# Splitting every second store of a cross-attention kernel into 112 lines, twice seven lines and two single lines

## The chip, the cores and the metric

One core of one Trainium2 chip runs the kernel. The metric is the device time of one execution in microseconds (us); lower is better.

## The reference

For each of 64 batches, 512 rows of 512 features attend over a context of 77 rows; the result is added to the input. The kernel gets x and the context (`ctx_1024`) and returns x plus the attended context, all in float32.

```python
scores = jnp.einsum('brd,bfd->brf', H_real, H_fake)
weights = jax.nn.softmax(scores, axis=-1)
context = jnp.einsum('brf,bfd->brd', weights, H_fake)
return H_real + context
```

## The kernel before

The host transposes x and the context, so that a batch is one block of 128 lines (the partitions of SBUF), each with 2048 floats of x and 308 of the context, padded to 2368 floats (9472 bytes). The output of a batch is 128 lines of 2048 floats (8192 bytes); the host turns it back.

There are ten slots in SBUF (`UNROLL`), and batch b lives in slot b % 10. A batch is loaded with one transfer (L156; the very first in five parts, L159 and L162), its x is changed in place, and the slot is stored with one transfer (L177). Only the last two batches are stored in four chunks each (L168).

All transfers are issued by SP, in the order of `step` (L170). In step t SP waits until the four chunks of batch t - 2 are added, issues its store (L177), then waits until the store of batch t - 5 has landed (L181; the semaphore `stored` of the slot counts 16 for one store) and issues the load of batch t + 5 into that slot (L182). The first ten loads are issued at the start without a wait. So up to ten batches are under way, and the load of the last batch, 63, is issued in step 58, behind the store of batch 56.

On the other engines the work on a batch is spread over three steps. TensorE (PE) makes the scores of batch t (64 matmuls, L263), transposes the probabilities of batch t - 1 (L283) and the context of t - 1 (L273), and multiplies them for batch t - 2 (L296, 8 matmuls). ScalarE exponentiates (L349) and copies from PSUM, VectorE finds the maxima (L402), inverts the sums (L410), subtracts for the low halves (L382) and adds the result to x in place (L377), GpSimd normalises (L220) and arranges the context. The scores of a batch wait for its load (`x_loaded`), the adds for the context matmuls, and the store for the adds.

At the end SP waits for all stores of every slot.

Of the kernel before, what the change touches and what calls it, by code (L numbers as in the profile page):

```python
# [41 lines left out]
P = 128  # L42
UNROLL = 10
# [3 lines left out]
DMA = 16  # L47
WARM = 12
KEYS = 77
LINE = 64  # L50

class Batch:
# [10 lines left out]

def cross_attention(nc, xcT, outT):
    B, _, T, C, _ = outT.shape
    K, W = KEYS, xcT.shape[2]
    R = T * P
# [9 lines left out]
    with ExitStack() as stack:  # L78
# [6 lines left out]
        def semaphore(name):  # L85
            return stack.enter_context(nc.semaphore(name))
# [3 lines left out]
        x_sb = [slot[:, 0:T * R].rearrange("p (t c r) -> p t c r", t=T, c=C) for slot in xc_sb]  # L90
# [22 lines left out]
        stored = [semaphore(f"stored{s}") for s in range(UNROLL)]  # L113
# [26 lines left out]
        def steps(engine, step, end, peel=PEEL, rounds=ROUNDS):  # L140

            for t in range(peel):
                step(0, t)
            with engine.Fori(0, rounds) as i:
                for u in range(UNROLL):
                    step(i, peel + u)
            for t in range(peel + rounds * UNROLL, end):
                step(0, t)

        block = stack.enter_context(nc.Block())  # L150

        @block.sync
        def _(sp):
            def load(b):
                if b.offset > 0:
                    sp.dma_start(xc_sb[b.slot][:], xcT[b.index]).then_inc(x_loaded[b.slot], DMA)  # L156
                    return

                sp.dma_start(xc_sb[0][:, T * R:W], xcT[0, :, T * R:W]).then_inc(first_ctx_loaded, DMA)  # L159
                for t in range(T):  # L160
                    rows = slice(t * R, t * R + R)
                    sp.dma_start(xc_sb[0][:, rows], xcT[0, :, rows]).then_inc(first_loaded[t] if t else x_loaded[0], DMA)  # L162

            def store_by_chunk(b):

                for c in range(C):
                    sp.wait_ge(chunk_added, b.index * C + c + 1)
                    sp.dma_start(outT[b.index, :, :, c], x_sb[b.slot][:, :, c]).then_inc(stored[b.slot], DMA)  # L168

            def step(i, t):  # L170
                if t >= B:
                    store_by_chunk(Batch(i, t - 2))
                elif t >= 2:
                    b = Batch(i, t - 2)

                    sp.wait_ge(chunk_added, b.index * C + C)
                    sp.dma_start(outT[b.index], x_sb[b.slot][:]).then_inc(stored[b.slot], DMA)  # L177
                if UNROLL <= t + AHEAD < B:
                    b = Batch(i, t + AHEAD)

                    sp.wait_ge(stored[b.slot], b.round * DMA)  # L181
                    load(b)  # L182

            for t in range(UNROLL):
                load(Batch(0, t))

            steps(sp, step, peel=PEEL + UNROLL, rounds=ROUNDS - 2, end=B + 2)

            for s in range(UNROLL):
                by_chunk = s in ((B - 2) % UNROLL, (B - 1) % UNROLL)  # L190
                stores = len(range(s, B, UNROLL)) + (C - 1 if by_chunk else 0)
                sp.wait_ge(stored[s], stores * DMA)

        @block.gpsimd
        def _(pool):
# [276 lines left out]
```

## Time and profile before

| what | us |
|---|---|
| median of 3 runs | 368.07 (365.75 to 368.25) |
| the profiled execution, its own time | 367.38 |
| the span in the profile, first to last instruction | 365.5 |
| PE busy | 342.9 (94% of the span) |
| VectorE, ScalarE, GpSimd busy | 277.5, 267.7, 116.6 |
| transfers of queue q1 | 144.71 MB, 95.7% of 16 engines' span |

The engines' busy times are unions over the whole span, PE's with pipelined matmuls. A transfer runs on several of the 16 DMA engines, and the DMA rows are means over all sixteen: a share of 0.06 means that one of them is at work the whole time, or all of them for a sixteenth of it. Landing is when the last part of a transfer is in.

### The profile page before, as it was taken

How to read it: one execution, taken by the hardware profiler on the slowest of the kernel's cores; microseconds unless marked ns; L12 is line 12 of the kernel's file. 1: busy time of each engine (PE TensorE's matmuls, PEld its weight loads, DVE VectorE, ACT ScalarE, POOL GpSimd, SP SyncE). 2: the span in 40 equal slices, each digit the busy share in tenths (PEclk: the TensorE clock that was granted, in tenths of full speed). 3: DMA queues.
4: the chain of work that ended last, by engine and by line, in shares of the span. 5: the costliest groups of instructions: out<-in, count | busy, mean ns of one | idle time of the engine just before them, and what ended most of it. 6: DMA issues, size and time to landing. Idle time of an engine off the chain costs nothing.

```text
span 365.5 us, 13706 instructions
## 1 busy us (share of the span) xinstructions
PE 342.9 (94%) x5132; PEld 296.2 (81%) x5132; DVE 277.5 (76%) x519; ACT 267.7 (73%) x833; POOL 116.6 (32%) x262
## 2 busy tenths in 40 slices
PE   8799999999999999999999999999999999999953
PEld 6688888888888888888888878778787787887842
DVE  2388888888888888888888787777877878778655
ACT  1787778777887788778877776876867768668650
POOL 1332333323332333233323323323233133232310
PEclk9999999999999999999999999999999999999987
DMA  7999999999999999999999999999999999995547
GB/s 259 425 426 418 421 420 423 426 425 428 426 428 425 428 426 427 428 427 427 427 429 425 424 429 425 426 428 425 426 426 420 410 410 400 402 400 212 238 158 206
DMA packets 22959, 144.91 MB, mean 396 GB/s; under 512 B 2208, under 2 KB 6432, under 8 KB 6944
## 3 DMA queue, kind: packets, MB, share of 16 engines
q1 hardware_dynamic: 22944, 144.71, 95.7%
q8 instruction: 9, 0.15, 0.2%
q14 instruction: 6, 0.05, 0.0%
HBM read 77.59 MB, written 67.11 MB: 396 GB/s over the span
## 4 chain that ended last, share of the span: by engine, by line
PE 52%; DMA 39%; ACT 3%; issue 3%; DVE 1%; SPq 1%; ACTq 0%
PE scores L263 23%; DMA xc_sb<-xcT 23%; PE context L296 18%; DMA outT<-xc_sb 16%; PE pT_ps L283 6%; PE ctx_ps L273 4%; ACT exps L349 2%; DVE xc_sb L377 1%; ACT pT L319 1%; SPq L162 0%; DVE pT L382 0%; SPq L177 0%; SPq L159 0%; DVE inv_sum L410 0%; SPq L156 0%
## 5 line engine op out<-in xcount | busy, mean ns | idle before, releaser
L319 ACT ACTIVATE pT<-pT_ps 96x512 fp32r<-96x512 f32 (+2 forms) x192 | 113.3, 590 | 78.4 <-PE pT_ps L283 76.1
L377 DVE TENSOR_TENSOR xc_sb<-context,xc_sb 128x512 f32<-128x512 f32 x256 | 164.9, 685 | 0.6 <-PE context L296 0.3
L263 PE MATMUL scores<-xc_sb 128*64 128x77 f32 x4096 | 152.3, 231 | 10.6 <-DMA xc_sb<-xcT 10.6
L263 PEld LDWEIGHTS scores<-xc_sb 128*64 128x64 f32 x4096 | 142.3, 136 | 23.5 <-DMA xc_sb<-xcT 16.9
L220 POOL TENSOR_TENSOR probs<-exps,inv_sum 128x308 f32<-128x308 f32 (+1 forms) x128 | 73.4, 596 | 232.1 <-DVE inv_sum L410 136.2
L296 PE MATMUL context<-pT,ctx 128*128 128x512 f32 x512 | 137.4, 411 | 5.0 <-issue 2.7
L296 PEld LDWEIGHTS context<-pT,ctx 128*128 128x128 f32 x512 | 93.5, 193 | 22.7 <-issue 5.4
L349 ACT ACTIVATE exps<-scores,neg_max 128x77 f32<-128x77 f32 x256 | 78.1, 317 | 7.3 <-DVE neg_max L402 7.3
L402 DVE TENSOR_REDUCE neg_max<-scores 128x4 f32<-128x308 f32 x64 | 30.6, 478 | 68.4 <-PE scores L263 68.4
L319 ACT ACTIVATE ctx<-ctx_ps 128x512 fp32r<-128x512 f32 (+1 forms) x128 | 75.6, 591 | 2.3
L349 ACT ACTIVATION_READ_ACCUMULATOR exps<-scores,neg_max 128x1 f32 x256 | 51.4, 201 | 0.0
L382 DVE TENSOR_TENSOR pT<-pT_ps,pT 77x512 fp32r<-77x512 f32 x64 | 43.4, 678 | 6.1 <-ACT pT L319 6.1
L382 DVE TENSOR_TENSOR ctx<-ctx_ps,ctx 77x512 fp32r<-77x512 f32 x64 | 43.3, 677 | 0.1
L283 PE MATMUL pT_ps<-identity,probs 128*128 128x128 f32 x256 | 41.9, 286 | 0.3 <-DVE pT L382 0.3
L273 PEld LDWEIGHTS ctx_ps<-identity,ctx_cols 128*128 128x128 f32 x256 | 31.8, 140 | 9.4 <-issue 0.9
L273 PE MATMUL ctx_ps<-identity,ctx_cols 128*128 128x128 f32 x256 | 38.7, 273 | 0.7 <-DVE ctx L382 0.7
L283 PEld LDWEIGHTS pT_ps<-identity,probs 128*128 128x128 f32 x256 | 26.9, 141 | 6.1 <-issue 0.4
L205 POOL COPY ctx_cols<-xc_sb 128x308 f32<-128x308 f32 x64 | 28.4, 444 | 1.6 <-DMA xc_sb<-xcT 1.6
L206 POOL COPY ctx_cols<-xc_sb 128x180 f32<-128x180 f32 x64 | 21.6, 337 | 0.0
L410 DVE RECIPROCAL inv_sum<-row_sum 128x4 f32<-128x4 f32 x64 | 11.4, 178 | 7.6 <-ACT exps L349 2.7
L245 PE MATMUL context<-ones 128*128 128x512 f32 x12 | 5.0, 595 | 1.5 <-DVE ones L368 1.5
L245 PEld LDWEIGHTS context<-ones 128*128 128x128 f32 x12 | 3.7, 315 | 2.4 <-DVE ones L368 1.5
(11 smaller groups left out, 3.9 us busy)
## 6 DMA issues: line engine op xcount, KB each, us to landing
xc_sb<-xcT SPq DMA_DIRECT2D x63, 1184.0 KB, 18.0
outT<-xc_sb SPq DMA_DIRECT2D x62, 1024.0 KB, 15.4
outT<-xc_sb SPq DMA_DIRECT2D x8, 256.0 KB, 3.2
xc_sb<-xcT SPq DMA_DIRECT2D x4, 256.0 KB, 4.5
xc_sb<-xcT SPq DMA_DIRECT2D x1, 160.0 KB, 2.3
```

The costliest lines, as they stand in the source:

```text
L205: nc.gpsimd.tensor_copy(cols[:, :, 0:K], source[:])
L206: nc.gpsimd.tensor_copy(cols[:, :, K:K + Z], source[:, :, Q:K]).then_inc(ctx_cols_ready, 1)
L220: last = nc.gpsimd.tensor_tensor(probs[b.parity][:, :, cols], source, scale.to_broadcast(list(source.shape)), ALU.mult)
L263: last = nc.tensor.matmul(tiles(scores[b.parity])[h, t, :], x_sb[b.slot][:, t, c, h], ctxT_sb[b.slot][:, c, :], start=(c == 0), stop=(c == ...
L273: last = nc.tensor.transpose(ctx_ps[:, c * P:(c + 1) * P], ctx_cols[b.parity][:, c, :], identity[:])
L283: last = nc.tensor.transpose(pT_ps[:, t * P:(t + 1) * P], probs[b.parity][:, t, :], identity[:])
L296: last = nc.tensor.matmul(context[c][:], ctx[b.parity][n][:, c * P:(c + 1) * P], pT[b.parity][n][:], start=(n == 0), stop=(n == 1))
L319: return nc.scalar.activation(out, in_, ACT.Copy)
L349: last = nc.scalar.activation(exps[s][:, r, :], tiles(scores[s])[:, r, :], ACT.Exp, bias=neg_max[s][:, r:r + 1], accum_out=row_sum[s][:, r ...
L377: nc.vector.tensor_tensor(x, context[c][:].rearrange("p (t r) -> p t r", t=T), x, ALU.add).then_inc(chunk_added, 1)
L382: return nc.vector.tensor_tensor(out, value, high.bitcast(F32), ALU.subtract)
L402: nc.vector.tensor_reduce(neg_max[b.parity][:], tiles(scores[b.parity]), AX.X, ALU.max, negate=True).then_inc(neg_max_ready, 1)
```

## The change

Every second store, that of an even slot, is no longer one transfer of 128 lines but five: lines 0 to 111, lines 112 to 118, lines 119 to 125, line 126 and line 127, the last two each cut into sixteen pieces of 512 bytes. They are issued by SP one behind the other where the one store was issued. The stores of odd slots stay whole, and the last two batches are still stored by chunk. The semaphore of an even slot rises by 5 x 16 for a store, and the waits before a load and at the end count accordingly. The loads and all computation stay as they are.

```diff
--- before.py
+++ after.py
@@ -48,6 +48,7 @@
 WARM = 12
 KEYS = 77
 LINE = 64
+SHARE = 7
 
 
 class Batch:
@@ -149,6 +150,11 @@
 
         block = stack.enter_context(nc.Block())
 
+        BULK = P - 2 * SHARE - 2
+
+        def stores_of(slot):
+            return 1 if slot % 2 else 5
+
         @block.sync
         def _(sp):
             def load(b):
@@ -161,6 +167,18 @@
                     rows = slice(t * R, t * R + R)
                     sp.dma_start(xc_sb[0][:, rows], xcT[0, :, rows]).then_inc(first_loaded[t] if t else x_loaded[0], DMA)
 
+            def store(b):
+                out, x = outT[b.index], x_sb[b.slot]
+                if b.slot % 2:
+                    sp.dma_start(out, x[:]).then_inc(stored[b.slot], DMA)
+                    return
+
+
+                for lines in (slice(0, BULK), slice(BULK, BULK + SHARE), slice(BULK + SHARE, P - 2)):
+                    sp.dma_start(out[lines], x[lines]).then_inc(stored[b.slot], DMA)
+                for line in (slice(P - 2, P - 1), slice(P - 1, P)):
+                    sp.dma_start(out[line], x[line], max_dma_last_dim=R).then_inc(stored[b.slot], DMA)
+
             def store_by_chunk(b):
 
                 for c in range(C):
@@ -174,11 +192,11 @@
                     b = Batch(i, t - 2)
 
                     sp.wait_ge(chunk_added, b.index * C + C)
-                    sp.dma_start(outT[b.index], x_sb[b.slot][:]).then_inc(stored[b.slot], DMA)
+                    store(b)
                 if UNROLL <= t + AHEAD < B:
                     b = Batch(i, t + AHEAD)
 
-                    sp.wait_ge(stored[b.slot], b.round * DMA)
+                    sp.wait_ge(stored[b.slot], b.round * stores_of(b.slot) * DMA)
                     load(b)
 
             for t in range(UNROLL):
@@ -188,8 +206,8 @@
 
             for s in range(UNROLL):
                 by_chunk = s in ((B - 2) % UNROLL, (B - 1) % UNROLL)
-                stores = len(range(s, B, UNROLL)) + (C - 1 if by_chunk else 0)
-                sp.wait_ge(stored[s], stores * DMA)
+                whole = len(range(s, B, UNROLL)) - by_chunk
+                sp.wait_ge(stored[s], (whole * stores_of(s) + by_chunk * C) * DMA)
 
         @block.gpsimd
         def _(pool):
```

## Rows read from the trace of the kernel before

**Rows 1.** The page's slices: 40 equal parts of the span, 9.1 us each

```profile
PE   8799999999999999999999999999999999999953
PEclk9999999999999999999999999999999999999987
DMA  7999999999999999999999999999999999995547
GB/s 259 425 426 418 421 420 423 426 425 428 426 428 425 428 426 427 428 427 427 427 429 425 424 429 425 426 428 425 426 426 420 410 410 400 402 400 212 238 158 206
```

**Rows 2.** The chain that ended last, in time: start us, us, what

```profile
20.34 2.31 PE scores L263 x64
25.53 2.31 PE scores L263 x64
...
181.33 2.31 PE scores L263 x64
...
207.45 2.38 PE scores L263 x64
...
297.89 2.38 PE scores L263 x64
...
304.14 19.09 DMA outT<-xc_sb
323.25 19.67 DMA xc_sb<-xcT
342.96 2.38 PE scores L263 x64
```

**Rows 3.** PE's timeline near the end: start us, us, instruction, idle time before

```profile
337.34 2.38 PE L263 MATMUL scores<-xc_sb 128*64 128x77 f32 x64 [0.35 <-DMA xc_sb<-xcT]
...
342.96 2.38 PE L263 MATMUL scores<-xc_sb 128*64 128x77 f32 x64 [0.36 <-DMA xc_sb<-xcT]
```

**Rows 4.** SP's own waits: who for whom, us in total, times, longest

```profile
SPq L177 <- DVE xc_sb L377: 244.9, 62, 12.8
SPq L156 <- DMA outT<-xc_sb: 37.4, 23, 1.9
```

**Rows 5.** Lines L177, L156, L162: issues (ns min/median/max), time to landing

```profile
L177 SPq DMA_DIRECT2D outT<-xc_sb x62: 332/338/353, 21.3 to 352.2; - x62
...
DMA to landing us min/median/max: 4.0/15.4/19.1
...
L156 SPq DMA_DIRECT2D xc_sb<-xcT x63: 339/350/897, 3.1 to 323.2; - x63
...
DMA to landing us min/median/max: 7.4/18.0/26.2
...
L162 SPq DMA_DIRECT2D xc_sb<-xcT x4: 417/432/432, 1.2 to 2.6; - x4
```

**Rows 6.** Windows: us, busy by engine, then PEclk, DMA share and GB/s

```profile
120.00:180.00 60.00, 60.00 (x929) 52.52 (x926) 49.35 (x92) 47.69 (x149) 20.57 (x46) 1.00 1.01 427
290.00:325.00 35.00, 32.74 (x487) 28.16 (x486) 27.05 (x51) 26.13 (x86) 10.87 (x24) 1.00 1.01 405
337.40:338.60 1.20, 1.20 (x36) 1.20 (x38) 1.15 (x2) 1.16 (x3) 1.15 (x3) 1.00 0.07 27
342.80:344.20 1.40, 1.24 (x36) 1.24 (x38) 1.36 (x3) 1.36 (x3) 1.13 (x3) 1.00 0.06 23
...
360.80:364.60 3.80, 0.10 (x1) 0.00 (x0) 0.70 (x2) 0.00 (x0) 0.00 (x0) 0.94 0.96 276
```

## The prediction

> **What bounds the kernel now.** I read the page's slices first [rows 1]. The busy row of PE is full almost throughout, but so is the DMA row, and the GB/s row stands at 420 to 429 until the 30th slice, then falls to 400 to 410 for six slices while the DMA row still shows nines. The reader is to see that two things are full at once, and that something changes late.
>
> The chain that ended last tells which counts when [rows 2]. Up to 181.33 it is PE alone: one batch's scores follow the last at (181.33 - 20.34) / 31 = 5.19 us. From 207.45 on, the chain runs store, load, scores, store, load, scores, and PE's timeline has two neighbouring scores 342.96 - 337.34 = 5.62 us apart, each after a wait for a load [rows 3]. So 342.96 - 207.45 = 135.5 us are 24 batches of 5.65 us. The scores at 342.96 are those of the last batch, 63, so those at 181.33 are of batch 34 (five steps before 207.45). Had PE kept its pace, batch 63 would have started at 181.33 + 29 x 5.19 = 331.9. So transfers cost this kernel 11 us, and the tail behind 342.96 (22.5 us to the end of the span) is work of PE, ACT and DVE that starts when the last load is in.
>
> Which transfers? SP's waits say that a load waits for the store that frees its slot, 23 times, and not long each time [rows 4]; but a load then needs 18.0 us to land and a store 15.4 (medians, [rows 5]). At the pace of [rows 6], 427 GB/s, a batch's 1184 + 1024 KB (2.26 MB) would need 5.30 us, not 5.65; in 290:325 the mean is 405. Sixteen equal engines would thus be idle 6% of the time, which is one engine's share. The next two windows show that it is indeed one engine. In 337.40:338.60 and 342.80:344.20 all but the last of the outstanding work is done, and the DMA share is 0.07 and 0.06, that is 1/16: a single engine is still moving lines, at 23 to 27 GB/s, while fifteen wait. A transfer counts as landed when its slowest engine is done, so **one late engine** sets the 5.65 us.
>
> How late, and in what? One engine's pace is 427 / 16 = 26.7 GB/s: 0.307 us for a store's line of 8192 B, 0.355 for a load's of 9472. An engine has eight lines of each. If the late engine loads like the others, 5.65 - 8 x 0.355 = 2.81 us are left for its eight lines of a store, 0.350 us each; the 23 GB/s in 342.80:344.20 gives 0.356 for the same. I take 0.350. That its loads are not the slow part is the 27 GB/s of the other window.
>
> **The change part by part.** *The lines.* Only batches in even slots are split. Up to the last load (issued in step 58, behind the store of batch 56) 57 stores go out, 29 of them even. Per even store, an engine's eight lines become seven of the 112, plus whatever it gets of the twice seven, plus two pieces of 512 B. Pieces of that size are seen in the last stores: 276 GB/s [rows 6] is 17.3 GB/s an engine, 0.030 us a piece, 0.06 for two.
>
> How seven lines are dealt out, no row shows. The bounds are: both sevens to the same seven engines (these have 9 lines and two pieces, the other nine have 7), or to fourteen different ones (8 and 7). I take the first, since it is the dearer and nothing in the rows makes one transfer start where the last ended. The Trainium skill, "DMA: Bandwidth & Descriptors", section on why a DMA increments its semaphore by 16, says that such a queue uses the lowest-numbered engines, as many as divide the line count: by it both sevens go to engines 0 to 6, which no run here shows yet. The same page, in "Latency and other measured facts", names engines 7 and 15 as usually the slow ones; by that the late one would be among the relieved. The rows show one late engine, not which.
>
> If the late engine is one of the nine: 8 x 0.350 = 2.80 us become 7 x 0.350 + 0.06 = 2.51, 0.29 less, 29 times: 8.4 us. Its last load would land at 342.9 - 8.4 = 334.5.
>
> The seven loaded engines: 8 x 0.307 = 2.46 become 9 x 0.307 + 0.06 = 2.82, 0.37 more, 29 times: 10.6 us. Where do they stand now? Each has 64 loads and 57 stores up to the last load: 64 x 8 x 9472 + 57 x 8 x 8192 = 8.59 MB, 321.7 us at 26.7 GB/s. The first slice lost 9.1 x (1 - 259/427) = 3.6 us and the next ones some 0.6 [rows 1], so they could be done at 326 and now wait for the late engine. With the change: 336.6. That is a mean over them and the last load needs the slowest; I add 1 us, an estimate: 337.6. So the seven become the last, the late engine (334.5) and PE (331.9) are both ahead, and the last load lands 342.9 - 337.6 = 5.3 us earlier. The nine others get lighter and gain nothing.
>
> *The issues.* Four more per even step. Four issues in a row stand 0.42 to 0.43 us each [rows 5], so the load behind an even store is issued some 1.8 us later. SP waits 244.9 us for the adds over 62 steps [rows 4], so it stays in step, and the load then lies in a queue 18 us deep: nothing. Were the queues empty, it would cost 1.8 us in every second batch. A store now counts 80 instead of 16, no further wait.
>
> *The tail.* The split stores of slots 6, 8 and 0 lie behind the last load; the chunked stores of the last two batches are unchanged. 22.5 us stay.
>
> **Sum.** The profiled execution took 367.4 us (span 365.5), 0.7 under the median. 367.4 - 5.3 = 362.1; from the median, 362.8.
>
> **Rivals.**
> 1. *Neighbouring lines get in each other's way (slower).* In a 128-line store every engine has its own lines and all run at 26.7 GB/s. In the sevens, seven engines read seven lines that lie side by side, and in the single lines sixteen read one line. If, say, four engines that read four neighbouring lines share what one engine has now, a share takes 4 x 0.307 instead of 0.307, and the two shares cost up to 1.84 us more per even store, 54 us in all (411). For it: no row shows such a transfer at full pace. Against it: the engines are apart in time, so few meet. From 5.3 / 29 = 0.18 us per even store it eats the gain, from 0.31 it makes the kernel slower by 1%; at 0.9, half the most, it gives 384. The Trainium skill, "SBUF — State Buffer", section "Door 1: The DMA port swizzle", says that four neighbouring partitions share one port and that a port's pace is about one engine's; by it the sevens would fall under this rival wherever their engines meet.
> 2. *The late engine is among the seven.* Then its even stores go from 2.80 to 9 x 0.350 + 0.06 = 3.21, 0.41 more, 29 times 11.9 us: 380.0. By count it is 7 in 16.
> 3. *The sevens go to fourteen engines.* Then the loaded ones have 8 lines and two pieces, 326 + 29 x 0.06 + 1 = 328.7, and the late engine remains last at 334.5: 8.4 us, 359.7. PE's 331.9 would be the floor, 357.1.
>
> **How the numbers follow.** The forecast (late engine relieved, no meeting) 0.40. Rival 3 0.05. Rival 1 0.35: 0.15 where it only takes the gain, 0.20 beyond. Rival 2 0.20, half of what the count gives, a judgement: an engine that is alone in being late seems likelier at an end of the row than anywhere. One per cent is 3.7 us, about what a measurement of this kernel can tell from no change. Faster by over 1%: 0.40 + 0.05 = 0.45; within 1%: 0.15; slower: 0.20 + 0.20 = 0.40. The likeliest case alone lies in 360 to 364.5. The range goes from 358 (between rival 3 and PE's floor) to 384 (rival 2, and rival 1 up to half of its most); beyond are the worst of rival 1 and the floor, under 2 in 10.
>
> **What would show it.** Right: PE alone on the chain well past 181 us, scores of the last batch at 337 to 338, a GB/s row without the fall to 400, and just behind the last load several engines at work instead of one (a share near 7/16 for a moment). Rival 1: packets of the split stores longer than 0.307 us, and a period over 5.65 although the late engine has less. Rival 2: a share of 1/16 behind the last load for longer than now, and landings of more than 20 us. Rival 3: the share of 1/16 again, with an earlier last load. The SP timeline should show five issues in an even step, 2.1 us together. The prediction is wrong at its root if the late engine's lines take their slowness along to the engines that get them.

## The result, and the profile after

| | median us | from to |
|---|---|---|
| before | 367.73 | 365.75 to 368.25 (4 runs) |
| changed | 397.32 | 394.45 to 402.12 (4 runs) |

The ratio is 1.080, with an interval of 1.075 to 1.084: some 30 us slower, where 5.3 us faster was forecast. The profiled execution took 394.45 us, its span 392.7. Executions that took over 1.5% longer than the fastest of their kernel, for a reason that no run shows (one of the four of the changed kernel, up to two of the four of some variants, four of the seven with 112, 15 and 1 lines), count as slow, and the times of the experiments below are medians and ranges of the fast ones alone.

The page of the changed kernel, slices of 9.8 us, its counts of packets, and its chain by engine and line:

```profile
PE   8899999999988998998988878789878879988863
...
DMA  8999999999999999999999999999999999997538
GB/s 277 426 420 394 311 382 409 410 406 416 414 418 415 399 417 408 405 375 388 408 391 393 396 371 369 348 360 357 315 409 367 385 377 377 389 379 291 188 145 257
DMA packets 23456, 144.92 MB, mean 369 GB/s; under 512 B 2704, under 2 KB 6928, under 8 KB 7440
...
DMA 63%; PE 23%; ACT 4%; SPq 3%; issue 3%; DVE 2%; ACTq 0%
```

Against [rows 1], the GB/s row dips to 311 in the fifth slice already and then stands between 315 and 418, where it was 418 to 429 for thirty slices. The DMA row still shows nines: the engines are not idle, they move less. The chain is mostly made of transfers (63%).

The chain in time (start us, us, what):

```profile
59.72 1.86 PE context L314 x8
62.01 2.31 PE scores L281 x64
...
68.60 19.51 DMA xc_sb<-xcT
88.16 2.38 PE scores L281 x64
...
279.22 22.43 DMA outT<-xc_sb
301.83 22.03 DMA xc_sb<-xcT
323.90 2.38 PE scores L281 x64
...
330.16 19.44 DMA outT<-xc_sb
349.61 21.68 DMA xc_sb<-xcT
371.33 2.38 PE scores L281 x64
```

Before, PE alone carried the chain to 181.33 and the last batch's scores stood at 342.96 [rows 2]; now the first transfer enters it at 68.60 and the last scores stand at 371.33. The tail behind them is 392.7 - 371.3 = 21.4 us (22.5 before). So the loss, 28 us, lies wholly ahead of the last load.

PE's timeline near the end (start us, us, instruction, idle time before):

```profile
347.15 2.38 PE L281 MATMUL scores<-xc_sb 128*64 128x77 f32 x64 [1.22 <-DMA xc_sb<-xcT]
...
359.25 2.38 PE L281 MATMUL scores<-xc_sb 128*64 128x77 f32 x64 [1.52 <-DMA xc_sb<-xcT]
...
371.33 0.89 PE L281 MATMUL scores<-xc_sb 128*64 128x77 f32 x20 [1.52 <-DMA xc_sb<-xcT]
```

Two batches, one with a split store and one with a whole one, take 12.1 us here, 6.05 each, against the 5.62 of [rows 3].

SP's timeline of one even step and its waits (who for whom, us in total, times, longest):

```profile
335.54 1.08 SPq L178 DMA_DIRECT2D outT<-xc_sb  x3
336.66 0.55 SPq L180 DMA_DIRECT2D outT<-xc_sb  x2
337.85 0.36 SPq L162 DMA_DIRECT2D xc_sb<-xcT  x1
```

```profile
SPq L178 <- DVE xc_sb L395: 99.7, 31, 13.2
SPq L173 <- DVE xc_sb L395: 71.9, 29, 5.9
SPq L162 <- DMA outT<-xc_sb: 47.5, 28, 3.6
```

The five issues take 336.66 + 0.55 - 335.54 = 1.67 us, and SP still waits 171.6 us for the adds (244.9 in [rows 4]): the issues are hidden. Waits of a load for its slot's store grew only from 37.4 to 47.5 us. What got longer is the transfers, as the page's issues show (KB each, median us to landing), with the four small ones of an even store:

```profile
xc_sb<-xcT SPq DMA_DIRECT2D x63, 1184.0 KB, 20.2
outT<-xc_sb SPq DMA_DIRECT2D x31, 1024.0 KB, 19.4
outT<-xc_sb SPq DMA_DIRECT2D x31, 896.0 KB
outT<-xc_sb SPq DMA_DIRECT2D x62, 56.0 KB
...
outT<-xc_sb SPq DMA_DIRECT2D x62, 8.0 KB
```

Whole stores, which were not touched, land after 19.4 us (15.4 in [rows 5]), loads after 20.2 (18.0).

**The single lines were not cut.** The page of before counts 22959 packets, 2208 of them under 512 B and 6432 under 2 KB. Now there are 497 more in all, 496 more under 512 B, and the number between 512 B and 2 KB is the same, 6928 - 2704 = 6432 - 2208 = 4224. The Trainium skill, "DMA: Bandwidth & Descriptors", section on why a DMA increments its semaphore by 16, says that such a queue uses the lowest-numbered engines, the largest number up to 16 that divides the count of lines; the numbers of engines agree. By it the first engine gets both sevens' first lines and both single lines.

The trace does not name a packet's engine, but an engine's next packet starts within some 5 ns of the end of its last, so packets can be strung together. In these strings the engine that lands last agrees with this: of the split store issued at 346.93 it reports five parts, at 367.22, 367.53, 367.85, 368.16 and 368.50, 0.31 us apart. It moves 7 + 1 + 1 + 1 + 1 = 11 lines at the ordinary pace where it had 8. By the working of the prediction that is 0.92 us more, 29 times: 326 + 26.7 + 1 = 353.7 for the last load, a time of 378. The other 17.6 us up to 371.3 are not in any engine's count of lines. The last load's sixteen parts show the same: before, fifteen landed at 328.1 to 331.2 us and one at 342.9; now fourteen landed by 358.7, one at 364.7 and this engine's at 371.3. So the others alone are 22 us later than all were before.

### The profile page after: what moved, and what is told of

Read it like the earlier page. It is cut to its first block, busy times and chain, and to the rows that moved or that the text cites. A ratio compares the mean times of both kernels' runs of the same rounds, so it can differ in the third digit from the quotient of the medians.

```text
span 392.7 us, 13998 instructions
## 1 busy us (share of the span) xinstructions
PE 344.3 (88%) x5132; PEld 296.2 (75%) x5132; DVE 277.5 (71%) x519; ACT 268.1 (68%) x833; POOL 116.8 (30%) x262
## 2 busy tenths in 40 slices
DMA packets 23456, 144.92 MB, mean 369 GB/s; under 512 B 2704, under 2 KB 6928, under 8 KB 7440
## 4 chain that ended last, share of the span: by engine, by line
DMA 63%; PE 23%; ACT 4%; SPq 3%; issue 3%; DVE 2%; ACTq 0%
DMA xc_sb<-xcT 39%; DMA outT<-xc_sb 24%; PE scores L281 12%; PE context L314 7%; PE pT_ps L301 3%; ACT exps L367 3%; SPq L178 2%; DVE xc_sb L395 2%; PE ctx_ps L291 1%; ACT pT L337 1%; SPq L168 0%; SPq L180 0%; DVE pT L400 0%; ACTq L79 0%; DVE inv_sum L428 0%
## 5 line engine op out<-in xcount | busy, mean ns | idle before, releaser
L314 PE MATMUL context<-pT,ctx 128*128 128x512 f32 x512 | 135.9, 408 | 5.0 <-DVE pT L400 2.7
L314 PEld LDWEIGHTS context<-pT,ctx 128*128 128x128 f32 x512 | 92.2, 190 | 22.8 <-issue 5.4
L301 PEld LDWEIGHTS pT_ps<-identity,probs 128*128 128x128 f32 x256 | 27.1, 142 | 6.0 <-issue 0.6
## 6 DMA issues: line engine op xcount, KB each, us to landing
xc_sb<-xcT SPq DMA_DIRECT2D x63, 1184.0 KB, 20.2
outT<-xc_sb SPq DMA_DIRECT2D x31, 1024.0 KB, 19.4
```

Source lines behind the costliest of these rows:

```text
L301: last = nc.tensor.transpose(pT_ps[:, t * P:(t + 1) * P], probs[b.parity][:, t, :], identity[:])
L314: last = nc.tensor.matmul(context[c][:], ctx[b.parity][n][:, c * P:(c + 1) * P], pT[b.parity][n][:], start=(n == 0), stop=(n == 1))
```

## The experiments

The theories were then: (a) the late engine is among the seven, (b) the first engine has eleven lines, (c) lines of split stores hinder each other. Rivals for each are in the expectations. The edits are against the changed kernel, and of most only the main lines are shown: the lines that they replace and the count of the semaphore, which follows the number of transfers, are left out. Stores that an edit does not touch are whole, as in the kernel before, which took 366.9 to 367.2 us beside them.

**112 and 16 lines.** Every engine has eight lines as before.

```diff
-                for lines in (slice(0, BULK), slice(BULK, BULK + SHARE), slice(BULK + SHARE, P - 2)):
+                for lines in (slice(0, 112), slice(112, 128)):
-                for line in (slice(P - 2, P - 1), slice(P - 1, P)):
```

> Even stores as two transfers, 112 lines and 16 lines, nothing else changed: every engine has eight lines again. Theory 'count' (the time follows the lines of the fullest engine and nothing else): the late engine is the bound as before, 365 to 369 us, and behind the last load one engine alone is at work. Theory 'neighbours' (112 lines in sevens, and few lines side by side, are read more slowly than 128 in the usual order): the late engine's even stores grow too, by 0.3 us or more, so 377 to 395 us, and the GB/s in the middle of the run falls under 427 while the DMA share stays at 1.

373.33 us, ratio 1.020 (1.015 to 1.024). So 6 us are lost with no engine's count changed. The GB/s row has the dip in the fifth slice too, and the windows (120 to 180, 190 to 260, 260 to 330 us; the last two numbers are the DMA share and GB/s) are a little under the 427 of [rows 6]:

```profile
GB/s 258 426 423 417 344 408 422 424 410 420 418 421 415 411 413 422 414 414 427 421 414 415 406 422 414 405 425 418 395 395 414 409 368 403 404 404 327 235 189 221
```

```profile
120.00:180.00 60.00, 59.39 (x931) 51.97 (x928) 48.63 (x92) 47.06 (x145) 20.86 (x47) 1.00 1.01 416
190.00:260.00 70.00, 64.44 (x987) 55.70 (x984) 52.23 (x98) 50.06 (x156) 22.09 (x49) 1.00 1.01 415
260.00:330.00 70.00, 63.68 (x964) 54.88 (x964) 52.22 (x98) 50.59 (x158) 21.81 (x48) 1.00 1.00 397
```

**Without the single lines.**

```diff
-                for line in (slice(P - 2, P - 1), slice(P - 1, P)):
-                    sp.dma_start(out[line], x[line], max_dma_last_dim=R).then_inc(stored[b.slot], DMA)
```

> The changed kernel without the transfers of lines 126 and 127, which stay unwritten in even slots: the fullest engines have 9 lines of an even store, where theory 'count' says that one engine of the changed kernel has 11, because the two single lines went out whole and by one engine. Count: last load at 326 + 29 x 0.31 + 1 = 336, so 360 to 362 us. Neighbours: 29 x 0.64 = 18.6 us more (what the last engine of the changed kernel has beyond its three extra lines), 376 to 381 us. If the single lines cost nothing: about 394 us as the changed kernel.

388.48 us, ratio 1.062 (1.057 to 1.067). The single lines are worth 9 of the 30 us; 15 us come with the two sevens, over the 112 and 16 lines, of which 29 x 0.35 = 10.2 us are what the count gives if the late engine gets a ninth line. And the late engine shows where it stands. These are its packets at three even stores: durations in ns of its last lines, S where it reports a part, L a load's line:

```
371 375 S 374 S 346 S L
371 371 S 369 S 346 S L
375 352 380 S 369 S 365 S L
```

The engine whose store lines take 0.35 to 0.38 us here has a line of each seven. **It is one of the seven.**

**112, 15 and 1 lines.**

```diff
+                for lines in (slice(0, 112), slice(112, 127), slice(127, 128)):
```

> Even stores as 112 lines, 15 lines and one line: by count one engine has 9 lines, fourteen have 8, one has 7. Count, with the late engine the one that has 7: its last load lands at 334.5, the engine with 9 at 336, so 360 to 362 us. Count, with the late engine among those with 8: as before, 366 to 368 us; with it the one of 9: 377 us. Neighbours: at least 375 us whichever it is.

369.34 us (368.68 to 371.14), ratio 1.005 (1.001 to 1.010). No gain: by the count the late engine keeps eight lines.

**The single lines really in sixteen pieces.** Each line goes in two transfers of sixteen pieces of 256 B, one piece for each engine.

```diff
+                for n in (P - 2, P - 1):
+                    for half in (slice(0, H), slice(H, P)):
+                        sp.dma_start(flat_out[n:n + 1, :, half], flat_x[n:n + 1, :, half]).then_inc(stored[b.slot], DMA)
```

> The changed kernel with each of the two single lines really in pieces over sixteen engines: two transfers of 16 pieces of 256 bytes for each line, seven transfers per even store. With the late engine among the seven it has 9 lines and four pieces: last load at 342.9 + 29 x 0.45 = 356, so 380 us (the second rival of the prediction); with 8 to 10 us more, as the run without the single lines had beyond its count, 388 to 390. With the late engine relieved: 360 to 364.

393.67 us (392.85 to 395.01), ratio 1.071 (1.067 to 1.075). The packets are there this time:

```profile
GB/s 271 429 422 394 267 382 404 407 418 403 417 413 413 378 424 359 416 366 381 415 358 369 354 358 362 329 424 379 406 394 367 408 266 399 411 390 385 220 171 214
DMA packets 27300, 144.93 MB, mean 369 GB/s; under 512 B 6610, under 2 KB 10834, under 8 KB 11346
```

But only 3 us come back. That the lines went whole is a mistake in the reading of the change, and not what makes most of the loss: in pieces the single lines still cost 5 us over the run without them.

**A staircase: 112, 6, 4, 3, 2 and 1 lines.**

```diff
+                for lines in (slice(0, 112), slice(112, 118), slice(118, 122), slice(122, 125), slice(125, 127), slice(127, 128)):
```

> Even stores as 112, 6, 4, 3, 2 and 1 lines. If each transfer of n lines goes to the first n engines, the number of landings that an engine has in an even store tells which it is: 6 for the first, then 5, 4, 3, 2, 2, and 1 for all others. The late engine is told by its odd stores, 2.8 us from landing to landing against 2.45. Theory 'late engine among the seven': it shows 2 to 6 landings. Theory 'late engine relieved': 1. The first engine has 12 lines: by count its last load lands at 326 + 29 x 4 x 0.31 + 1 = 363, so 387 us; a late first engine 395 us or more.

400.97 us, ratio 1.092 (1.089 to 1.096), the slowest of all. In its packets the slow engine reports two parts of an even store (361 371 380 S 351 S L), of the 112 and of the six lines alone: so, if a transfer of k lines uses the first k engines, it is the fifth or sixth. The Trainium skill, "DMA: Bandwidth & Descriptors", section "Latency and other measured facts", names engines 7 and 15 as usually slower than the others, and ties this, as a best guess, to transfers that GpSimd issues; here SP issues all. By those numbers it would have one part to report of the split store. The trace shows otherwise, here and in the run without single lines.

**Four transfers of 32 lines, side by side or every fourth line.** Every engine has two lines of each.

```diff
+                for lines in (slice(0, 32), slice(32, 64), slice(64, 96), slice(96, 128)):
```

```diff
+                for n in range(4):
+                    lines = slice(n, P, 4)
```

> Even stores as four transfers of 32 neighbouring lines; every engine has eight lines. Count: the late engine is the bound as before, 366 to 369 us. Neighbours: lines that lie side by side are read more slowly when several engines read them at once, so 371 to 400 us, and GB/s in 120:180 falls under 420 (427 before) at a DMA share of 1.

> Even stores as four transfers of every fourth line (32 lines each, 4 apart); as many transfers and lines an engine as the run with neighbouring lines. Count: 366 to 369 us, the same as that run. Neighbours: 366 to 369 us and 424 GB/s or more in 120:180, clearly under that run. If the number of transfers costs by itself, both are slower alike.

Side by side 376.84 us, ratio 1.029 (1.023 to 1.034); every fourth line 370.54, ratio 1.011 (1.007 to 1.015). The counts and the number of transfers are equal, so 6 us come from which lines go together. They go together in SBUF and in the output alike, so on which side they hinder each other is not shown. The GB/s rows, first of the neighbouring lines, then of every fourth:

```profile
GB/s 259 423 425 412 310 382 406 404 423 424 425 424 422 423 424 420 422 417 418 411 405 366 417 405 401 413 409 386 414 402 366 394 404 421 402 395 393 262 235 215
```

```profile
GB/s 248 425 426 418 422 378 422 424 424 426 426 425 426 427 424 426 421 419 423 427 427 426 424 427 424 426 423 409 391 394 391 383 390 423 391 402 353 177 181 245
```

The dip to 310 in the fifth slice is that of the changed kernel; every fourth line has one slice of 378, and otherwise holds 418 to 427 up to the 27th slice. The Trainium skill, "SBUF — State Buffer", section "Door 1: The DMA port swizzle", says that four neighbouring partitions share a port; the direction agrees, but no run here shows the port itself.

**Without the sevens** (112 lines and two single ones), and **sevens of every second line** (and no single lines).

```diff
+                for lines in (slice(0, 112), slice(126, 127), slice(127, 128)):
```

```diff
+                for lines in (slice(0, 112), slice(112, 126, 2), slice(113, 126, 2)):
```

> The changed kernel without the two transfers of seven lines, which stay unwritten in even slots: 112 lines and two single lines. Theory 'late engine among the seven': it now has 7 lines, its last load lands at 342.9 - 29 x 0.35 = 332.8; the engine with both single lines has 9, last load at 337, so 361 us, and up to 368 with what splitting cost the run of 112 + 16 lines (6 us). Theory 'single lines': still 385 us or more, as these are all there.

> As the run without the single lines (388.5 us), but the seven lines of a transfer are every second one of lines 112 to 125 and not neighbours: lines and engines are the same. Count with the late engine among the seven: 378 us for both. Neighbours: this run is nearer to that count than the other, 380 to 385 us. If it stays at 388 the sevens' neighbourhood is not what costs the 10 us over the count.

Without the sevens 372.11 and 372.76 us, although fifteen engines have fewer lines than before and only the first has nine: 4 us over the 368 that the count and the split's 6 us give, and no run says why. Sevens of every second line: 385.39, ratio 1.053 (1.049 to 1.057), 3 us under the run without single lines. That the lines of a seven lie side by side, the place that the prediction's first rival named, is worth 3 us only.

**Relieving the late engine less often.** Only slots 0 and 5 are split, into 112 lines and four times four lines that lie four apart; or by columns, with the last 1 KB of all lines in two transfers of its own.

```diff
+                if b.slot % 5:
+                for lines in (slice(0, 112), slice(112, P, 4), slice(113, P, 4), slice(114, P, 4), slice(115, P, 4)):
```

```diff
+                if b.slot % 5:
+                for lines, cols in ((slice(0, P), slice(0, cut)), (slice(0, P - 4), slice(cut, T * R)), (slice(P - 4, P), slice(cut, T * R))):
```

> Only slots 0 and 5 are split, as 112 lines and four transfers of four lines that lie four apart, so that the first four engines take 11 lines and all others 7; 12 such stores go out up to the last load. With the late engine the fifth or sixth: its last load lands at 342.9 - 12 x 0.35 = 338.7, that of the four at 327 + 12 x 0.92 = 338, so 363 us (0.99 of before); with stalls of 0.3 us a split store 366. With the late engine among the first four: 342.9 + 12 x 1.05 = 355.5, 380 us.

> Only slots 0 and 5 are split, and by columns: 128 lines without their last 1 KB, then that 1 KB of lines 0 to 123 and of lines 124 to 127, which by count go to the first four engines. The late engine is relieved of 8 KB in such a store, the four have 24 KB more, as in the run with 11 and 7 lines: 338.7 and 338, so 363 us. The long part keeps the order of a whole store, so if the order of the 112 lines is what stalls, this run is the faster of the two by 2 us or more; if the pieces of 1 KB are slow (0.06 us against 0.04), the slower.

375.51 us, ratio 1.024 (1.020 to 1.028), and 370.64, ratio 1.013 (1.009 to 1.016). Both miss the 363 by far: even where only every fifth store is split, it costs more than the relief gives.

**What stalls: the 112 lines alone, two halves, and two eights.**

```diff
+                for lines in (slice(0, 112),):
```

```diff
+                for lines in (slice(0, 64), slice(64, 128)):
```

```diff
+                for n in range(2):
+                    lines = slice(n, P, 2)
```

```diff
+                for lines in (slice(0, 112), slice(112, 120), slice(120, 128)):
```

> Even stores are the 112 lines alone; lines 112 to 127 of every even slot's output are left out. Every engine then has 7 lines instead of 8, the late one too, so by the count of lines the late engine is done at 342.9 - 29 x 0.35 = 332.7, PE's floor is 331.9, and the time should be near 357. If the 112 lines stall by themselves, as the run with 112 and 16 lines suggests (6 us over the kernel before with unchanged counts), it is 362 to 368; if the stalls come only with the transfers that follow the 112 lines, it is 357 to 359.

> Even stores as two transfers of 64 neighbouring lines, four to each engine, so that every engine has its eight lines as before. By the count of lines: no change, 367. If lines that lie side by side are what stalls, four neighbouring lines now belong to one engine and two engines hardly meet: 366 to 369, below the 376.8 of four transfers of 32. If any splitting of a store costs, by the number of transfers: a third of the way, 370 to 371.

> Even stores as two transfers of every second line, four lines to each engine, counts as before. By the count: 367. If neighbouring lines read by two engines stall: as the 64 neighbouring lines, 366 to 369, since an engine's lines span eight of its own. If splitting alone costs: 368 to 369, a third of what four transfers of every fourth line cost (3.4 us).

> Even stores as 112 lines and twice eight lines, all 128 lines written, no single lines. The two eights go to the same eight engines, which have 9 lines, the other eight have 7. By the count, with the late engine among the eight: its even stores go from 2.80 to 3.15 us, 29 x 0.35 = 10.2 us, 377; with it among the other eight: the loaded ones end at 326 + 29 x 0.31 = 335, 360 to 361. With the stalls of the run with 112 and 16 lines on top (6 us) and the late engine among the eight: 383, and as the run of 112 and twice seven lines, 388, if unequal engines stall more.

The 112 lines alone took 355.92 and 360.54 us, about the 357 of the count and PE's floor: the time shows no cost of its own. The packets do: in this run 148 store lines stalled (the next part says how that is counted), nearly as many as with the 16 lines behind them (174), so the 112 lines stall with nothing behind them. The halves: 373.98 (369.06 to 374.18) side by side, ratio 1.012 (1.004 to 1.020), and 370.28 (369.71 to 372.70) for every second line, ratio 1.011 (1.007 to 1.014). Every second line costs the same as every fourth (370.5), so by these two it is not the number of transfers that counts. The neighbouring halves lie higher in the median, but not by more than their scatter; the pair does not settle what the 32 lines showed. In the profiled runs the dip in the fifth slice is again with the neighbours and not with the others; first the neighbouring halves, then every second line:

```profile
GB/s 264 425 422 408 323 415 419 422 420 429 421 426 426 423 423 424 426 413 425 419 407 413 403 397 396 407 396 409 393 383 380 403 395 379 404 389 375 271 149 247
```

```profile
GB/s 256 426 425 417 420 422 415 420 422 430 423 429 426 424 425 427 427 426 429 428 427 427 422 428 426 426 425 427 423 397 374 395 394 368 400 386 291 184 175 243
```

The two eights took 381.48 and 385.73 us, everything written and no single lines. That is some 10 us over 112 and 16 lines. Against these its edit moves eight lines, one each, from the last eight engines to the first eight, the late one among them, and 10.2 us is what the count gives for its ninth line. So the late engine's ninth line (10 us) and the split into 112 and the rest (6 us) account for the two eights; two sevens without single lines cost some 5 us more, 3 of them for lines side by side.

**Where the time went in the packets.** In the trace's packets a store line takes 0.309 us in the median in every run, and a load line 0.356. What differs is the lines that stall, as lines that take far longer than the median are called here: store lines of more than 395 ns and load lines of more than 450. Their time over the median, summed from 20 to 330 us and divided by 16 engines, stands beside the time of the same profiled execution, less the 367.4 us of before:

| even store | store lines stalled: number, us per engine | load lines stalled: number, us per engine | us over before |
|---|---|---|---|
| whole (before) | 5, 0.1 | 116, 2.5 | 0 |
| every second line | 54, 0.7 | 189, 4.6 | 2.3 |
| every fourth line | 61, 0.7 | 267, 5.6 | 2.1 |
| 112, 16 | 174, 3.5 | 322, 6.7 | 5.8 |
| 64, 64 | 208, 3.8 | 343, 8.1 | 6.8 |
| 32 x 4 | 213, 3.9 | 340, 8.8 | 6.5 |
| 112, 8, 8 | 252, 6.3 | 482, 12.9 | 18.4 |
| 112, 7, 7 | 164, 3.3 | 687, 16.8 | 18.9 |
| 112, 7, 7, 1, 1 (changed) | 231, 4.7 | 672, 16.6 | 27.1 |
| 112, 6, 4, 3, 2, 1 | 291, 6.0 | 724, 19.2 | 33.6 |

Where the counts are as before (rows two to six), the time goes up with the stalled time, in the main: 2 to 7 us more of the one, 3 to 10 more of the other. Where engines have unequal counts, loads stall about twice as often. Three quarters of the added stall of the changed kernel, 14.1 of 18.7 us, are on load lines, which the change does not touch.

But a mean over sixteen engines is not what the last one loses. Strung together, the changed kernel's packets tell the engines apart by their lines of a split store. Over two batches an engine with seven of them stalls 0.87 us in the mean, one with nine 0.60, and the first, with eleven, 0.52 (0.09 before, over all engines). For the first engine this closes the sum: 19 store lines at 0.309 and 16 load lines at 0.356 are 11.57 us, with 0.52 of stalls 12.09, the 12.1 that two batches take. So its own stalls cost some 29 x 0.43 = 12 us, an estimate, of the 17.6 beyond its count; the rest is not accounted for.

Some two thirds of the stalled time are thus on the nine engines with the fewest lines, which have time to spare. Before, too, 107 of the 116 stalled load lines come after 260 us, where the chain already waits for transfers and the GB/s row falls [rows 1]; from 290 to 325 us the load lines' time over the median is 1.77 us an engine, 5.1%, and the GB/s fell by 5.2%, from 427 to 405. There the fifteen engines that are ahead do not fall idle, their load lines take longer. So part of the stalls may be how an engine that is ahead waits, and part is loss: with equal counts, 112 and 16 lines already stall 174 store lines and cost 6 us. That being out of step makes the stalls is not shown; stalls and the dip of the fifth slice come right behind the first split stores, when the engines have had little time to fall out of step. No run shows a single stall's cause.

No version that wrote everything was faster than the kernel before.

## Why the prediction was wrong

**What bounds the kernel** was read rightly in its main part: transfers, the last load, and one late engine of 0.350 us a line (its slow packets are mostly 0.32 to 0.38; its part of the last load landed at 342.9, the other fifteen by 331.2). Three readings on the way were wrong. The fall to 405 GB/s is not fifteen engines waiting idle for one: the DMA share of that window is 1.01 [rows 6], and load lines that took longer account for it. The window at 27 GB/s does not show that the late engine's loads are not slow, as its four packets are store lines too (314, 380, 371 and 366 ns); that its loads take the ordinary 0.356 is seen in the packets of the run without single lines. And the first rival's 384 and 411 take the gain of 5.3 us off twice: by its own price they are 389 and 416.

**The first step that failed** is "the late engine is one of the nine". It is one of the seven. Its even stores grow to nine lines, and the second rival's working without the pieces gives 342.9 + 29 x 0.35 = 353.1 for the last load, 377.5 in time. The rival had 0.20, less than the 7 in 16 of the count, because an engine at an end of the row seemed likelier to be alone in being late. That judgement rested on nothing in the rows. The two eights show the price of the ninth line: some 10 us over 112 and 16 lines.

**The second is the single lines.** "Two pieces of 512 B" for each engine, 0.06 us, were two whole lines on the first engine, which makes eleven lines and 378 by the count, as late as the late engine; in the changed kernel it is this engine that lands last. The prediction took the size of the pieces from the words of the change. By the run with real pieces, the mistake itself is worth 3 us; the single lines in all are worth 9.

**The third, and the largest, is the forecast that no lines meet**, the first rival left out of the sum, which put the cost of splitting itself at nothing. By the count alone, late engine and single lines together, the kernel would have taken 378; 397.3 was measured, and the 19 us between are lines that took longer than the count has them. 6 of them are seen with 112 and 16 lines, where all counts are unchanged. On the engine that lands last stalls make some 12, as worked out above. That the mean stall of all engines grew by 18.7 us, nearly the same figure, is no proof, as most of it is on engines that were ahead. The rival was right that neighbouring lines cost (6 us between the two runs with 32 lines), but wrong in place and price. It put all of it in the sevens and the single lines, up to 54 us; the sevens' neighbourhood is worth 3 us, and most of the stalled time is on loads. "The engines are apart in time, so few meet" was the argument against it; the fifth slice, right behind the first split stores, shows the dip at its deepest, and how far apart the engines are there no row shows.

**Both sevens on the same seven engines** was right (the slow engine has a line of each), and so was the cost per line of the loaded engines. **The issues** were hidden as said, at 1.67 instead of 2.1 us. **The tail** kept its 21.4 of 22.5 us. **PE's floor** of 331.9 is far from the changed kernel's 371.3.

**What would show it:** of the signs listed, those of both rivals came together: store lines of over 0.395 us, a period of 6.05 us, landings of more than 20 us in the median of the loads. The last load's own engine was, in the profiled run, the first one with its eleven lines. The sign for the root error (slowness taken along with the lines) did not come: the lines of the other engines keep 0.309 us in the median.

Open stay the cause of a single stall, how much of the stalled time is loss and how much waiting, and whether four neighbouring lines share a port here.

## What to carry to other kernels

Before lines are moved off a slow DMA engine, find out which engine it is and which engines the small transfers will use; the reports that each engine writes for its part of a transfer helped to tell both here. Count the packets of the profile to see whether a requested cut happened. A transfer of all 128 lines gives each of the sixteen engines the same work, and here that was worth more than a line taken from one of them: every splitting that wrote all lines, even with equal counts, cost some 2 us or more.

## What the runs showed of the hardware that was not expected

- A single line of 8192 contiguous bytes went as one packet by one engine although a smaller last dimension was asked for (no packet between 512 B and 2 KB was added).
- One engine is late on store lines only, mostly 0.32 to 0.38 us against 0.309, in every run whose packets were read, on different chips; by the staircase it is the fifth or sixth.
- Four transfers of every fourth line are 6 us faster than four of 32 neighbouring lines, over 31 stores of the same size.
- Load lines of 9472 B stalled 672 times in the changed kernel (116 before), though no load was changed. Engines with fewer lines of a split store stall more: 0.87 us over two batches with seven lines, 0.60 with nine, 0.52 with eleven.
